# Graph message passing: one-hot matrices made by GpSimd, part of the message sum moved from TensorE to VectorE

## The diff under test

GpSimd makes `hot` for step i+1 behind the gathers of step i+3: it copies the window's node numbers and the receivers of the step into two small tiles, waits for both copies, and makes four 128x128 comparisons. TensorE waits for `hot` ahead of its sums. In chunks 2 and 3 VectorE adds the 192 columns of the first part into those of the second, behind a wait for its own product; TensorE multiplies the first part in chunks 0 and 1 only. The semaphores `m_dot` and `m_cross` are merged.

```diff
-def one_hots(dve, g, out, sc, w):
-
-    nodes = g.iota_node[:, bass.ds(w * (P // 2), P)].rearrange("p (a n) -> p a n", a=1).broadcast_to([P, CHUNKS, P])
-    receivers = g.rec[:, bass.ds(sc * CHUNKS, CHUNKS), 0:1].broadcast_to([P, CHUNKS, P])
-    return dve.tensor_tensor(out, nodes, receivers, ALU.is_equal)
...
+        nodes = sb("nodes_m", [P, P])
+        whose = sb("whose_m", [P, CHUNKS])
...
+            def receivers(i, u):
+
+                sc, w = step_of(nc, pool, g.code, i)
+                pool.wait_ge(m_used, i + 1)
+                pool.sem_inc(g.asked, 1)
+                pool.wait_ge(m_hot, i * 3 + 3)
+                pool.sem_inc(g.asked, 1)
+                pool.tensor_copy(nodes[:], g.iota_node[:, bass.ds(w * (P // 2), P)]).then_inc(m_hot, 1)
+                pool.tensor_copy(whose[:], g.rec[:, bass.ds(sc * CHUNKS, CHUNKS), 0]).then_inc(m_hot, 1)
+                pool.wait_ge(m_hot, i * 3 + 5)
+                pool.sem_inc(g.asked, 1)
+                for c in range(CHUNKS):
+                    ins = pool.tensor_scalar(hot[:, u % 2, c, :], nodes[:], whose[:, c:c + 1], None, ALU.is_equal)
+                ins.then_inc(m_hot, 1)
+
             senders(0, 0)
             for u in range(TURN - 1):
                 gather(u, u)
+            pool.sem_inc(m_hot, 3)
+            receivers(0, 0)
             with pool.Fori(0, turns) as t:
                 for u in range(TURN):
                     gather(t * TURN + u + TURN - 1, (u + TURN - 1) % TURN)
+                    receivers(t * TURN + u + 1, u + 1)
...
                     out = ps_a[:, u % 2, :]
+                    pe.wait_ge(m_hot, i * 3 + 6)
                     for c in range(CHUNKS):
                         rows = msg[:, u % 2, c]
                         pe.matmul(out[:, 0:D + 1], hot[:, u % 2, c, :], rows[:, 2 * D:3 * D + 1], start=(c == 0),
                                   stop=False, skip_group_check=True)
-                        pe.matmul(out[:, 0:D], hot[:, u % 2, c, :], rows[:, D:2 * D], start=False, stop=False,
-                                  skip_group_check=True)
-                        mm = pe.matmul(out[:, MUL:D], hot[:, u % 2, c, :], rows[:, MUL:D], start=False,
+                        mm = pe.matmul(out[:, 0:D], hot[:, u % 2, c, :], rows[:, D:2 * D], start=False,
                                        stop=(c == CHUNKS - 1), skip_group_check=True)
+                        if c < HALF:
+                            pe.matmul(out[:, MUL:D], hot[:, u % 2, c, :], rows[:, MUL:D], start=False, stop=False,
+                                      skip_group_check=True)
                     mm.then_inc(m_used, 1)
...
                     dve.wait_ge(m_used, i + 1)
-                    one_hots(dve, g, hot[:, u % 2], sc, w)
                     add_sums(i, u, w_before)
...
                     dve.tensor_tensor(m[:, :, 1, 1:4, :], wt[:, :, 2:3, :].broadcast_to([P, CHUNKS, 3, MUL]),
-                                      f[:, :, 0, 1:4, :], ALU.mult)
-                    dve.wait_ge(m_cross, i + 1)
+                                      f[:, :, 0, 1:4, :], ALU.mult).then_inc(m_cross, 1)
+                    late = msg[:, u % 2, HALF:, :]
+                    dve.wait_ge(m_cross, i * 4 + 4)
+                    dve.tensor_tensor(late[:, :, D + MUL:2 * D], late[:, :, D + MUL:2 * D], late[:, :, MUL:D], ALU.add)
+                    dve.wait_ge(m_cross, i * 4 + 2)
```

More of the change, by code:

```diff
@@ L376, in stage_messages @@
         m_cross = ctx.enter_context(nc.semaphore("m_cross"))
-        m_dot = ctx.enter_context(nc.semaphore("m_dot"))
         m_prod = ctx.enter_context(nc.semaphore("m_prod"))
         m_used = ctx.enter_context(nc.semaphore("m_used"))
+        m_hot = ctx.enter_context(nc.semaphore("m_hot"))
         m_clear = ctx.enter_context(nc.semaphore("m_clear"))
@@ L383, in stage_messages @@
         block = ctx.enter_context(nc.Block())
+        HALF = CHUNKS // 2
         @block.sync
@@ L540, in _ @@
                     dve.wait_ge(m_used, i + 1)
-                    one_hots(dve, g, hot[:, u % 2], sc, w)
                     add_sums(i, u, w_before)
                     dve.wait_ge(m_vsh, i + 1)
-                    dve.tensor_tensor(dot, v[:, :, 0, 1, :], v[:, :, 1, 2, :], ALU.add).then_inc(m_dot, 1)
+                    dve.tensor_tensor(dot, v[:, :, 0, 1, :], v[:, :, 1, 2, :], ALU.add).then_inc(m_cross, 1)
                     dve.tensor_tensor(f[:, :, 1, 1, :], v[:, :, 2, 2, :], v[:, :, 1, 3, :], ALU.subtract)
@@ L547, in _ @@
                                       ALU.subtract).then_inc(m_cross, 1)
-                    dve.wait_ge(m_dot, i * 2 + 1)
-                    dve.tensor_tensor(dot, dot, v[:, :, 2, 3, :], ALU.add).then_inc(m_dot, 1)
+                    dve.wait_ge(m_cross, i * 4 + 1)
+                    dve.tensor_tensor(dot, dot, v[:, :, 2, 3, :], ALU.add).then_inc(m_cross, 1)
                     m = msg[:, u % 2, :, 0:3 * D].rearrange("p c (a b d) -> p c a b d", a=3, b=4)
@@ L556, in _ @@
                     dve.tensor_tensor(m[:, :, 1, 1:4, :], wt[:, :, 2:3, :].broadcast_to([P, CHUNKS, 3, MUL]),
-                                      f[:, :, 0, 1:4, :], ALU.mult)
-                    dve.wait_ge(m_cross, i + 1)
+                                      f[:, :, 0, 1:4, :], ALU.mult).then_inc(m_cross, 1)
[3 more added lines that the diff above has]
+                    dve.wait_ge(m_cross, i * 4 + 2)
                     dve.tensor_tensor(m[:, :, 2, 1:4, :], wt[:, :, 3:4, :].broadcast_to([P, CHUNKS, 3, MUL]),
                                       f[:, :, 1, 1:4, :], ALU.mult)
-                    dve.wait_ge(m_dot, i * 2 + 2)
+                    dve.wait_ge(m_cross, i * 4 + 3)
                     dve.tensor_tensor(m[:, :, 1:3, 0, :], wt[:, :, 0:2, :], f[:, :, :, 0, :],
```

## The computation

```python
s = node_features[:, :MUL][sender]
v = node_features[:, MUL:].reshape(-1, MUL, 3)[sender]
dot = jnp.einsum('eui,ei->eu', v, sh1)
crs = jnp.cross(v, sh1[:, None, :])
m0 = (w[:, 0] * s + w[:, 3] * dot * inv_sqrt3) * inv_sqrt2
m1 = (w[:, 1, :, None] * s[:, :, None] * sh1[:, None, :] + w[:, 2, :, None] * v
      + w[:, 4, :, None] * crs * inv_sqrt2) * inv_sqrt3
agg0 = jax.ops.segment_sum(m0, receiver, num_segments=NN) / AVG_NEIGH
agg1 = jax.ops.segment_sum(m1.reshape(-1, MUL * 3), receiver, num_segments=NN)
```

## Baseline

| | |
|---|---|
| median of 3 runs | 2864.96 us (2863.88 to 2866.03) |
| profiled execution | 2865.09 us, span 2863.4 us |
| TensorE busy | 2139.1 us (75%) |
| VectorE busy | 2243.7 us (78%) |
| ScalarE busy | 1524.4 us (53%) |
| GpSimd busy | 1647.8 us (58%) |
| steps of the message stage | 164 (count of the comparison that makes `hot`) |

### Its profile

The page is one execution under the profiler, slowest core; times in us unless marked ns, Lnnn a source line. Parts: engine busy times, 40 slices in busy tenths (PEclk is TensorE's granted clock), DMA queues, the critical chain, the costliest instruction groups (busy, mean ns, idle before and its releaser), DMA issues. The chain is left out here.

```text
span 2863.4 us, 42465 instructions
## 1 busy us (share of the span) xinstructions
PE 2139.1 (75%) x9798; PEld 1637.9 (57%) x9798; DVE 2243.7 (78%) x3529; ACT 1524.4 (53%) x4337; POOL 1647.8 (58%) x1837
## 2 busy tenths in 40 slices
PE   1699999999999999679715666565666666666667
PEld 0477777777777777433214555454545555455546
DVE  5588888888888888745556778778878877878884
ACT  0578787878787878323223444443444344444434
POOL 4466666666666666332256666666666666666640
PEclk8799999999999999789957787888877787878788
DMA  3422222222222223289755666666666666666640
GB/s 106 160 82 84 82 83 82 84 81 84 83 83 82 84 82 83 67 217 256 219 161 165 166 170 173 167 171 172 167 170 173 168 174 166 175 169 171 172 128 19
DMA packets 159528, 385.09 MB, mean 134 GB/s; under 512 B 48226, under 2 KB 63970, under 8 KB 159234
## 3 DMA queue, kind: packets, MB, share of 16 engines
q0 software_dynamic: 102352, 314.72, 39.4%
q1 hardware_dynamic: 56882, 58.72, 7.5%
q10 hardware_dynamic: 272, 11.42, 1.1%
HBM read 358.30 MB, written 38.11 MB: 138 GB/s over the span
## 5 line engine op out<-in xcount | busy, mean ns | idle before, releaser
L1455 POOL DMA_INDIRECT kv_e<-kv_rows,edge x768 | 727.7, 948 | 421.3 <-issue 217.6
L452 ACT ACTIVATE vsh<-feat,rec_a 128x256 f32<-128x256 f32 x1980 | 806.9, 496 | 19.9 <-DMA feat<-in_x_rows,idx 19.9
L420 POOL DMA_INDIRECT feat<-in_x_rows,idx x668 | 674.1, 1009 | 237.9 <-issue 236.5
L1614 PE MATMUL ps_sum<-kv_e,ident 128*128 128x264 f32 x1536 | 472.7, 472 | 353.0 <-issue 239.1
L1614 PEld LDWEIGHTS ps_sum<-kv_e,ident 128*128 128x128 f32 x1536 | 356.1, 237 | 456.5 <-issue 256.2
L499 PE MATMUL ps_a<-msg,hot 128*128 128x257 f32 x1312 | 408.8, 393 | 0.0
L501 PE MATMUL ps_a<-msg,hot 128*128 128x256 f32 x1312 | 390.4, 379 | 0.0
L503 PE MATMUL ps_a<-msg,hot 128*128 128x192 f32 x1312 | 320.1, 325 | 0.0
L501 PEld LDWEIGHTS ps_a<-msg,hot 128*128 128x128 f32 x1312 | 248.6, 189 | 36.2
L503 PEld LDWEIGHTS ps_a<-msg,hot 128*128 128x128 f32 x1312 | 248.8, 190 | 35.0
L1742 DVE TENSOR_TENSOR kv_e<-kv_e,ps_query 128x1024 f32<-128x1024 f32 x192 | 225.3, 1215 | 45.9 <-ACT ps_query L1533 30.2
(11 more groups left out here) (412 smaller groups left out, 3321.5 us busy)
## 6 DMA issues: line engine op xcount, KB each, us to landing
ef<-in_ef_t SPq DMA_DIRECT2D x84, 256.0 KB
kv_e<-kv_rows,edge POOLq DMA_INDIRECT x768
rows_e<-in_ef_t ACTq DMA_DIRECT2D x1, 11152.0 KB, 40.2
rows_e<-rows SPq DMA_DIRECT2D x41, 272.0 KB
feat<-in_x_rows,idx POOLq DMA_INDIRECT x668
kv_rows<-kv SPq DMA_DIRECT2D x20, 260.0 KB
x<-x_rows SPq DMA_DIRECT2D x23, 128.0 KB
xw<-in_x_rows SPq DMA_DIRECT2D x22, 128.0 KB
```

The costliest lines, as they stand in the source:

```text
L420: pool.indirect_dma_start(out=feat[:, u, c, 0, :, :].rearrange("p a b -> p (a b)"), out_offset=None, in_=g.x_rows, in_offset=bass.Indirect ...
L452: ins = act.activation(vsh[:, u % TURN, c, j, :, :], feat[:, u % TURN, c, 0, :, :], ACT.Copy, scale=rec_a[:, u % 2, c, 1 + j:2 + j])
L1455: pool.indirect_dma_start(out=kv[:, u, s, :], out_offset=None, in_=g.kv_rows, in_offset=bass.IndirectOffsetOnAxis(ap=edge[:, u, s, DH + 1: ...
L1614: mm = pe.matmul(out, g.ident[:], kv[:, u, s, D:], start=(s == 0), stop=False, skip_group_check=True)
```

## On the chip

New time over old: 1.1301, so slower.

The changed kernel takes 3237.86 us (median of 8 runs, 3234.47 to 3240.01) against 2865.08 us before (8 runs): ratio 1.1301, 95% interval 1.1289 to 1.1313, 373 us slower. The profiled execution took 3236.26 us, span 3234.5 us. The forecast was slower, 3010 us in a range of 2900 to 3110 us: the direction holds, the time lies above the range, and the loss is 2.6 times the one forecast (373 us against 145 us).

A forecast was written before the change was run, and what follows sets the result against it. GpSimd's in-order queue was taken to become the message stage's limit: 5.62 + 1.8 = 7.4 us a step, 0.9 us more, 148 us over 164 steps. Forecast 3010 us, between 2900 and 3110 us.

The forecast's parts named there:

- The slack of GpSimd is 0.88 us a step and the new work does not fit.: Message stage: GpSimd waits 0.88 us for VectorE at each index copy; 1.8 us of new work exceeds that.
- The gathers and the index copy take 5.62 us a step.: GpSimd's existing work per message step: four gathers of 1.01 us, 0.36 us of issue behind each, and the copy.
- Four comparisons and the large copy cost 0.27 us each, with the small copy and handling 1.8 us.: GpSimd's new work per step: five 128x128 operations 1.35 us, small copy 0.18 us, register load, semaphores and waits 0.3 us.
- The sum.: GpSimd's message step: 5.62 us old work plus 1.8 us new gives 7.4 us, 0.9 us more than now.
- VectorE about even, TensorE 0.65 us lighter, and this turns into waiting.: Per step VectorE loses a 0.69 us comparison, gains a 0.55 us addition plus wait; TensorE, about 5.85 us, waits for the matrix.
- Both halves would allow 6.0 us a step.: Message stage: TensorE at about 5.85 us and VectorE about even would together allow some 6.0 us a step.
- The other side, small GpSimd operations of 0.1 us each or hidden in the issue gaps.: New GpSimd work fits its slack; step about 6.3 us, held by VectorE and ScalarE's products, 2832 us; chance of faster 0.12.

## Afterwards

### Why the prediction had the direction right and the size wrong

The main cause of the measured loss is that GpSimd's queue became the limit of every step. With the one-hot matrix on GpSimd and nothing else changed the kernel took 3202.87 us against 2876.62 us before on the same chip, a stage 323 us longer; with the matrix back on VectorE and the rest of the change kept it took 2916.65 us. In the changed kernel GpSimd's work and issue gaps fill the whole step, 8.8 us where a step took 6.5 us before, without a wait for another engine: 2.3 us more a step over 164 steps.

- *The slack of GpSimd is 0.88 us a step and the new work does not fit.* Right. After the change its wait for VectorE at the index copies, 108.6 us in 800, was 0.6 us.
- *The gathers and the index copy take 5.62 us a step.* Too high: four gathers of 1.005 us, 0.94 us of issue gaps and the copy of 0.19 us make 5.15 us once GpSimd never waits. The gap ahead of a gather was 0.51 us behind an index copy that had waited and is 0.17 us behind one that has not; the first gather of a step, now behind a comparison, has 0.16 us for 0.30.
- *Four comparisons and the large copy cost 0.27 us each, with the small copy and handling 1.8 us.* This is the step that failed. The price came from one fill and one select of the same shape, but these are other operations. The comparison took 0.695 us in the mean, 2.78 us a step for 1.08 us. Of that 0.60 us is its own: with the cross and dot products and the addition left out of VectorE the mean was 0.602 us, and cut into 64-column halves a half took 0.43 us, so about 0.27 us is the instruction's and 2.5 ns each column's. The copies took 0.77 us for 0.45. The matrix cost 3.75 us a step, with 0.20 us ahead of the first comparison.
- *Nothing was set down for GpSimd and VectorE working side by side.* This term was missing. With the cross products, the dot product and the addition left out of VectorE the stage was 122 us shorter, 0.74 us a step, at an unchanged program of GpSimd, and this is a part of what the comparisons and copies cost above; the longest comparison fell from 1.393 to 0.623 us and the copies from 0.413 and 0.357 to 0.300 and 0.188 us. The Trainium skill, page SBUF — State Buffer, section "Who interferes with whom", says that a VectorE instruction with two SBUF inputs contends with a GpSimd instruction that reads SBUF, and that one with at most one SBUF input, outside its two-port modes, does not. The trace agrees: VectorE's products with one input in PSUM stayed in that run, and no comparison ran over 0.623 us beside them, where the cross and dot products, with both inputs in SBUF, had brought single comparisons to 1.393 us. Beside the addition, which has both inputs in SBUF too, it was the addition that lost time (up to 0.68 us, for 0.56 us beside a gather), and the comparison kept its 0.59 us.
- *The sum.* 5.15 + 3.75 = 8.9 us against the forecast's 7.4; the stage shows 8.8 (800 us over 91 steps), since some instructions overlap a little. The forecast was 0.5 us too high on the old work and 1.95 us too low on the new, so by luck the first error hid a part of the second.
- *VectorE about even, TensorE 0.65 us lighter, and this turns into waiting.* Right on VectorE (busy 5.9 us a step for 5.8) and on the waiting: TensorE waited 190 us in 800 for the matrix, VectorE 254 us for TensorE. TensorE was lighter at the full clock only: with the matrix back on VectorE its work came to 5.85 us a step, but in the changed kernel, at a mean granted clock of 0.90, to 6.7 us. With TensorE doing all twelve products again and no addition the stage was even 41 us shorter, because GpSimd's two copies then took 0.30 and 0.19 us. They had been stretched beside the cross and dot products, and none of them had run beside the addition; why the two no longer met was not measured.
- *Both halves would allow 6.0 us a step.* This was never reached. With the matrix on VectorE, the addition and the fewer products made the kernel 40 us slower: VectorE's 6.4 us of work and 0.39 us of waiting for TensorE give 6.77 us. The 41 us of one comparison and the 40 us of the other are near each other by chance; one is GpSimd's collisions, the other VectorE's length.
- *The other side, small GpSimd operations of 0.1 us each or hidden in the issue gaps.* It did not come: no copy took under 0.18 us, no comparison under 0.59 us, and the issue gaps gave back 0.49 us a step (1.42 to 0.94 us), a part of the 3.75 us that came in.

The lower clock of TensorE was no cause of the loss, although it fell from 1.00 to 0.90 in this stage and the mean 256-column product rose from 379 to 422 ns: TensorE still waited for the matrix, GpSimd waited for no other engine, and with all twelve products on TensorE at the same 0.90 the stage was shorter.

### What to carry to other kernels

Before moving work to an engine that looks 65% busy, lay out its queue for one step and compare the slack with the price of that very operation, from a row of the same operation and not only of the same shape; where there is none, give it a bound of two or three times the neighbour (here a comparison took 0.695 us for the 0.27 us that a fill and a select had suggested). Add what both engines lose while they work side by side on SBUF. And when two halves of a change relieve different engines, ask what each engine's step would be with only that half: here neither half was a gain.

### What the runs showed of the hardware

- GpSimd's comparison with a per-partition operand took 0.59 us for 128 columns and 0.43 us for 64, its copy 0.30 us for 128 columns and 0.19 us for 4: per column 2.5 ns against 0.9 ns ((0.299 - 0.188) / 124). The Trainium skill, page GPSIMD Engine Reference, section "Engine selection", calls GpSimd's one-input operations roughly line-rate. The copy agrees, with 0.9 ns a column beside VectorE's 1.04 ns ((0.685 - 0.419) / 256 us, from its operations of 512 and 256 columns); the comparison, with 2.5 ns, does not, and its measured time decides.
- GpSimd and VectorE can both lose time when they work side by side on SBUF, and a small instruction loses most for its size: a 128x4 copy of GpSimd took 0.63 us beside VectorE's subtraction and 0.18 us alone, while VectorE's 128x512 subtraction rose from 0.685 to 0.745 us in the mean. These are lines of the timeline of the changed kernel, two steps in a row:

```profile
649.62 0.18 POOL L428 COPY whose_m<-rec 128x4 f32 x1
...
658.76 0.77 DVE L558 TENSOR_TENSOR feat<-vsh 128x512 f32<-128x512 f32 x1
658.94 0.63 POOL L428 COPY whose_m<-rec 128x4 f32 x1
```

- Gathers issued by GpSimd were stretched too, up to 1.30 us for a median of 0.972 us in the changed kernel, and no further than 1.06 us with the cross and dot products and the addition left out of VectorE.
